# Attention pooling over embedded sequences: category products of the hidden layer over 50 positions in one range instead of two

### Which function is being tuned?

```python
seq  = concat([emb_item_id[item_id], emb_item_cat[item_cat]], -1)   # 64 + 32 wide
t    = broadcast(tgt[:, None, :], seq.shape)
cat  = concat([seq, t, seq - t, seq * t], -1)
h    = relu(cat @ w1 + b1)                                          # 96 wide
w    = softmax(h @ w2 + b2, axis=1)
pool = sum(w * seq, axis=1)
# then a small MLP over user, candidate and the two pooled vectors
```

### What does the change do?

In the common path of a block the category product is issued once over positions 0 to 50 instead of once over 24 to 50 and once over 0 to 24. It stands ahead of the branch; the branch is then followed at once by the id products of the first 24 positions. In the path taken when the later positions are needed (`add_rest`) the restart of the category part is dropped, and its last id product no longer carries the stop mark.

```diff
             def add_rest(v, i):
-                begin_cats(v, i, HEAD, LQ, False)
                 for x in range(2):
                     pe.drain()
                     for r in range(STRIPS):
-                        add_ids(i, r, (r + x) % 2, restT, HEAD, REST, x == 1)
+                        add_ids(i, r, (r + x) % 2, restT, HEAD, REST, False)
                 pe.drain()
...
-                    begin_cats(v, i, HEAD, LQ, True)
+                    begin_cats(v, i, 0, LQ, False)
                     site = f"rest_products{len(reach_sites)}"
                     pe.br_cmp(reach[v], 1, on_true=site, on_false=site + "_done", comp_op="IS_EQ")
                     nc.switch_bb(site + "_done")
                     reach_sites.append((site, nc.cur_bb.parent, v, i))
-                    begin_cats(v, i, 0, HEAD, False)
 
                     for r in (0, 2):
                         add_ids(i, r, 0, idT, 0, HALF, False)
```

### What does the profiler show before the change?

How to read it: one execution, slowest core, us unless ns; L and a number is a source line. 1 busy time by engine, 2 the same in 40 slices (tenths; PEclk the granted TensorE clock), 3 DMA queues, 4 the chain that set the end, 5 groups by cost and what they waited for, 6 DMA issues and landing times.

```text
span 5006.9 us, 233032 instructions
## 1 busy us (share of the span) xinstructions
PE 4631.8 (93%) x87194; PEld 3127.3 (62%) x87194; DVE 4015.5 (80%) x11706; ACT 2195.2 (44%) x4766; POOL 2617.8 (52%) x2593
## 2 busy tenths in 40 slices
PE   4999999999999999999999999999999999999998
PEld 2666666666666666666666666666666666666664
DVE  6888888888888788888888878888787887888771
ACT  2444444444444444444444444444444444444443
POOL 6555554555554555555455445545555555555552
PEclk9999999999999999999999999999999999999998
DMA  3234233323333333333233333333333333233331
GB/s 63 60 65 71 61 75 59 60 74 60 61 74 60 60 64 71 60 61 74 60 62 73 60 60 69 67 60 60 74 61 60 63 73 60 62 74 61 60 60 9
DMA packets 151068, 315.34 MB, mean 63 GB/s; under 512 B 92935, under 2 KB 93769, under 8 KB 133833
## 3 DMA queue, kind: packets, MB, share of 16 engines
q0 software_dynamic: 81152, 82.74, 20.1%
q1 hardware_dynamic: 69067, 218.86, 12.5%
HBM read 299.75 MB, written 1.65 MB: 60 GB/s over the span
## 4 chain that ended last, share of the span: by engine, by line
PE 69%; issue 11%; DVE 9%; POOL 4%; ACT 4%; DMA 1%; DVEq 1%; POOLq 1%; ACTq 0%; SPq 0%
PE cp L583 33%; PE hb L549 11%; PE hb L544 8%; PE lp L630 7%; DVE onehot L1091 4%; POOL rows L387 4%; PE misc L655 3%; PE lp L678 2%; PE hb L525 2%; ACT restT L887 1%; ACT prob L860 1%; DMA rows<-in_emb_item_id,idx 1%; DVE sorted_keys L980 1%; DVE keys L985 1%; PE misc L691 1%
## 5 line engine op out<-in xcount | busy, mean ns | idle before, releaser
L387 POOL DMA_INDIRECT rows<-in_emb_item_id,idx x2488 | 2550.2, 1025 | 2274.9 <-PE lp L678 1538.3
L1091 DVE TENSOR_SCALAR onehot<-cat_of,table_row 128x1536 bf16<-128x1536 f16 (+1 forms) x4096 | 2492.0, 646 | 291.7 <-PE cp L583 289.6
L583 PE MATMUL cp<-onehot,cat_parts 128*32 128x384 bf16 x49152 | 2396.3, 340 | 226.7 <-DVE onehot L1091 108.6
L583 PEld LDWEIGHTS cp<-onehot,cat_parts 128*32 128x32 bf16 x49152 | 1448.2, 98 | 1044.7 <-issue 538.8
L837 ACT ACTIVATE hid<-hb,poolT 96x400 f32<-96x400 f32 x2048 | 1040.7, 585 | 1320.8 <-PE hb L549 1320.8
L549 PE MATMUL hb<-seq_area,w_id 64*96 64x96 f32 x8192 | 624.1, 268 | 0.0
L549 PEld LDWEIGHTS hb<-seq_area,w_id 64*96 64x96 f32 x8192 | 471.4, 159 | 199.9 <-issue 131.6
L846 ACT ACTIVATE seq_area<-cp 128x384 f32<-128x384 f32 (+1 forms) x512 | 262.0, 512 | 736.8 <-PE cp L583 736.8
L1116 DVE SCALAR_TENSOR_TENSOR w_id<-prod_id,candT,wseq_id 128x96 f32<-128x96 f32 x2048 | 512.0, 308 | 0.0
L544 PE MATMUL hb<-seq_area,w_cat 32*96 32x208 f32 (+1 forms) x8192 | 483.2, 349 | 5.8 <-ACT hid L837 3.5
L630 PE MATMUL lp<-hid,w_cols 96*32 96x400 f32 x4096 | 451.1, 510 | 2.2 <-ACT hid L837 1.3
(11 more groups left out here) (118 smaller groups left out, 2126.9 us busy)
## 6 DMA issues: line engine op xcount, KB each, us to landing
cat_of<-cat_turned SPq DMA_DIRECT2D x128, 1600.0 KB
rows<-in_emb_item_id,idx POOLq DMA_INDIRECT x2488
idx_raw<-in_seq_item_id SPq DMA_DIRECT2D x128, 25.0 KB
idx_raw<-in_seq_item_cat SPq DMA_DIRECT2D x128, 25.0 KB
cat_turned<-cat SPq DMA_DIRECT2D x128, 12.5 KB
rows<-in_emb_item_id,idx_fixed POOLq DMA_INDIRECT x16
rows<-in_emb_item_cat,idx_fixed POOLq DMA_INDIRECT x16
rows<-in_emb_user,idx_fixed POOLq DMA_INDIRECT x16, 5.8
```

The costliest lines, as they stand in the source:

```text
L387: return pool.indirect_dma_start(out=dst, out_offset=None, in_=table, in_offset=bass.IndirectOffsetOnAxis(ap=at, axis=0))
L583: last = nc.tensor.matmul(cp[m % 2][s, 0:w * LANES], cat_parts[:, c, k, :], onehot[m % 2][:, c, 0:w * P].rearrange("p (l x) -> p l x", x=P ...
L1091: V.tensor_scalar(onehot[m % 2][:, c, 0:w * P], cat_of[u][:, a * P:(a + w) * P], table_row[:, c:c + 1], None, ALU.is_equal).then_inc(oneho ...
```

### How fast was the old version?

| | before |
|---|---|
| time, median of 3 runs | 5005.24 us |
| profiled execution: its time, its span | 5008.86 us, 5006.9 us |
| mean granted TensorE clock | 0.972 |
| TensorE matmul busy | 4631.8 us (93%), 87194 records |
| TensorE weight load busy | 3127.3 us (62%) |
| VectorE, ScalarE, GpSimd busy | 4015.5, 2195.2, 2617.8 us |
| category products, matmul records (line 544) | 483.2 us, 8192 records |
| id products, matmul records (line 549) | 624.1 us, 8192 records |

### What was predicted before the run?

TensorE, busy 93% of the span, was taken to set the pace; 0.08 us saved 512 times gives 41 us, 38 net after VectorE waits: 5005 - 38 = 4967 us, with 4925 to 5003 holding it 8 times in 10.

### What happened to the run time?

Change in run time: +5.5%.

The changed kernel takes 5282.17 us (median of four runs, 5258.86 to 5283.24). The kernel before, four runs beside it, has a median of 5008.18 us. The ratio is 1.055, with a 95% interval of 1.0523 to 1.0578: the change costs about 275 us. The prediction was 4967 us.

A forecast was written before the change was run, and what follows sets the result against it.

The forecast's parts named there:

- The half as many matmuls and weight loads are otherwise off the path: In each block's category products: fewer matmuls and weight loads were given no time in the sum.
- The whole "VectorE" wait of 108.6 us: TensorE's whole idle time for VectorE's one-hot blocks, 108.6 us, beside TensorE busy 93% of the span.
- wider waves save the 0.08 us: In each block's category products: first wave lasts 0.25 us, about 0.08 us too long; two 400-column waves avoid that.
- 41 us had been forecast: Gain before VectorE's waits: 0.08 us saved in each of 512 blocks, 41 us; 38 us net.
- The forecast's own terms, 0.33 + 0.33 + 0.10: First category to first id product: two 400-column waves plus the switch, given as 0.77 to 0.78 us, not 0.86.
- the switch to the id products: End of a block's category products: about 0.10 us over the streaming pace, which stays after the change.
- The danger that the prediction named: Branch ahead of id products not hidden: 0.12 us each, 61 us less 41 saved, about 5025 us.
- the chance of 0.07: The prediction's chance that the changed kernel is slower by over 1%.

### Why was the prediction wrong?

**The main cause of the measured 5.5% was not in the prediction at all: the change moved TensorE's loop against the blocks of 256 instructions in which its program is fetched.** The change takes 16 instructions out of each hidden block, 192 ahead of the loop and 128 in each pass. At each of the 60 returns to the loop's start TensorE then stops twice, for 3.17 and 1.60 us, where it stopped once for 2.45 us (and rarely a second time, 0.22 us in the mean), and runs longer at 1.2 GHz afterwards (533 us in the trace against 287 us). Each of these long stops ends 1.4 us after a 16384-byte packet of its program has come in. The changed kernel with 192 instructions put in ahead of the loop took 4883.82 us, a ratio of 0.9645 to the kernel before; with 256 put in, 5309.77 us in one run. The kernel before, untouched but for 128 such instructions, took 4882.95 us (0.9655), and with 64 it went up to 5152.21 us in one run, from 5054.88 us on that chip, with the second stop in it.

**"The half as many matmuls and weight loads are otherwise off the path" is the step that failed.** The prediction gave the smaller number of instructions no term in its sum: it was taken for harmless when it falls. Their execution costs next to nothing, but their number places the loop's first and last instruction. The view that would have raised the question was at hand: in the kernel before TensorE stood idle at each return for 2.45 us in the mean, named after VectorE's one-hot blocks, though the loop's compare-and-branch lasted 2481 ns in the median, against 76 ns in the last pass, which does not jump. The whole "VectorE" wait of 108.6 us was read as a shortage of one-hot blocks. Nearly all of it is the stop at the return: it was 181.5 us after the change, with VectorE's work unchanged (4015.5 and 4017.2 us busy). The name is loose; with the 192 instructions in place the stop is split between two names of VectorE's, 54.2 and 56.3 us.

**That wider waves save the 0.08 us by which a block's first wave is longer than its columns need was wrong as well.** A wave is the category products of the four strips, side by side. The 0.08 us is paid once a block whatever the width. It fits the load of the first weights, before any column streams, but no run took that load away. The first wave took 0.25 us with 208 columns (0.17 us of streaming) and 0.41 us with 400 columns (0.33 us). From the first category product to the first id product a block takes 0.858 us in the median after the change and 0.870 us before: 0.012 x 512 = 6 us, where 41 us had been forecast. (The forecast's own terms, 0.33 + 0.33 + 0.10, add up to 0.76 us, not 0.77 to 0.78.)

**The rest of the sum held.** The 400 columns stream at the same pace in two waves of records as in four (0.33 us for 400 columns, 0.17 us for 208), and the switch to the id products, forecast at 0.10 us, stayed at about 0.12 us.

**The danger that the prediction named, that the branch right ahead of the id products costs 0.12 us a block, was not it.** No row stood behind the 0.12 us; the branch's records last 0.07 us, and the 0.858 us above hold it. With the two narrow ranges put back but both ahead of the branch, the ratio to the kernel before was 1.0052 (1.0017 to 1.0087), not 1.055. Slower was the right side of that warning for a wrong reason, and the chance of 0.07 for it was too small for a change to the length of a long loop's code.

### What carries over to other kernels?

An edit in an unrolled loop that is longer than what the engine keeps of its program moves every instruction behind it; compare the idle time at the loop's return before giving the difference to the edit's work. A loop's compare-and-branch that lasts microseconds (here 1.6 to 3.2 us in the median, 76 ns where it doesn't jump), or a stop once a pass in the middle of a run of equal matmuls in which the engine waits for nothing, is the sign. Test it with a pad ahead of the loop: here 64 to 256 single instructions moved the time between 4883 and 5310 us, more than the edit did by its work.

### What did the runs show of the hardware that was not expected?

- Eight kernels of nearly the same work took 0.9645 to 1.055 of the time of the kernel before. The kernel before itself went to 0.9655 with 128 instructions put in ahead of one engine's loop. A full block of 256 instructions ahead of the loop left both stops unchanged (3.26 and 1.60 us against 3.17 and 1.60 us).
- The first stop at the return was 3.2, 2.5, 1.9 and 1.5 us with the loop's last instruction 22, 86, 150 and 214 behind a boundary.
- The packets of instructions count the blocks: 829 with 13 blocks a pass, 768 with 12, and the difference is the number of passes, 61. Every block is fetched again in every pass.
- A jump back ended 1.44 us after the end of a packet of 16384 bytes, with a spread of 0.06 us or less over the 60 returns in six of the eight kernels.
- Idle stops cost twice. After a return of the kernel before 33 lookups took 3.03 us, with a mean granted clock of 0.57. They took 1.63 us at full clock elsewhere in the same trace. The window after the return, then the full-clock row:

```profile
1036.40:1039.40 3.00, 2.90 (x41) 0.57 0.16 26
```

```profile
2509.26 1.63 PE L583 MATMUL cp<-onehot,cat_parts 128*32 128x384 bf16 x33
```
